# Small-level merges of a chunked delta rule: one 128x128 matmul per cell, or four column tiles of 32

### Which function is being tuned?

```python
def step(S, inp):
    qt, kt, vt, gt, bt = inp
    S = S * jnp.exp(gt)[..., None]
    err = jnp.einsum('bhk,bhkv->bhv', kt, S)
    delta = bt[..., None] * (vt - err)
    S = S + kt[..., None] * delta[:, :, None, :]
    ot = jnp.einsum('bhk,bhkv->bhv', qt, S)
    return (S, ot)
...
_, o = jax.lax.scan(step, S0, (tm(q), tm(k), tm(v), tm(g_eff), tm(beta)))
```

### What does the change do?

Each of the two merges of a small level is written as four matmuls per cell in place of one. Each of the four takes all 128 rows and 32 columns of the same spread operand as weights, and writes the 32 partitions of the bank that answer to these columns. The moving operand is the same (128 x 32) for all four. Nothing else differs: operands, waits, order, and the work of the other engines stay.

```diff
@@ merge_a
                     for t in range(CELLS):
-                        last = mm(bankY[:, t * NEAR:(t + 1) * NEAR], Bd[(SMALL * grp + l) % 2][:, t, :],
-                                  Tc[:, t, :] if l else near_eye[:, :])
+                        for j in range(NEARS):
+                            last = mm(bankY[near(j), t * NEAR:(t + 1) * NEAR], Bd[(SMALL * grp + l) % 2][:, t, near(j)],
+                                      Tc[:, t, :] if l else near_eye[:, :])
                     last.then_inc(Y_written, 1)
@@ merge_b
                     for t in range(CELLS):
-                        last = mm(bankD[:, t * NEAR:(t + 1) * NEAR], R[:, t, :], Ysb[:, t, :])
+                        for j in range(NEARS):
+                            last = mm(bankD[near(j), t * NEAR:(t + 1) * NEAR], R[:, t, near(j)], Ysb[:, t, :])
                     last.then_inc(D_written, 1)
```

### What did one profiled run look like?

The page is one execution under the profiler, slowest core; times in us unless marked ns, Lnnn a source line. Parts: engine busy times, 40 slices in busy tenths (PEclk is TensorE's granted clock), DMA queues, the critical chain, the costliest instruction groups (busy, mean ns, idle before and its releaser), DMA issues. The chain is left out here.

```text
span 1201.0 us, 22360 instructions; the slowest of 8 cores (1179.8 to 1201.0 us)
## 1 busy us (share of the span) xinstructions
PE 1077.5 (90%) x9132; PEld 815.2 (68%) x9146; DVE 520.3 (43%) x1095; ACT 469.3 (39%) x1203; POOL 325.5 (27%) x191
## 2 busy tenths in 40 slices
PE   5779999979989699989799879998499899997998
PEld 3259886679866498866799765555355566665665
DVE  5843234733337432347321222324688423334433
ACT  2563254552445532545522432112388243333111
POOL 0457141464314451414733220002570000000000
PEclk8775568965689755689755888999799999999999
DMA  4273112152122511110411003140372004000332
GB/s 111 90 212 106 53 37 71 64 155 67 61 56 68 139 67 52 37 70 3 145 65 57 1 10 123 53 121 8 109 202 105 1 1 146 1 1 1 97 109 65
DMA packets 56053, 88.19 MB, mean 73 GB/s; under 512 B 6320, under 2 KB 25104, under 8 KB 55952
## 3 DMA queue, kind: packets, MB, share of 16 engines
q1 hardware_dynamic: 55680, 86.50, 23.0%
q10 hardware_dynamic: 272, 0.26, 0.1%
HBM read 82.56 MB, written 4.19 MB: 72 GB/s over the span
## 5 line engine op out<-in xcount | busy, mean ns | idle before, releaser
L640 POOL TENSOR_TENSOR KQ<-KT,dec 128x2048 f32<-128x2048 f32 x28 | 132.3, 4725 | 122.9 <-PE bankQ L907 77.1
L907 PE MATMUL bankP<-XT,W 128*128 128x512 f32 x192 | 114.0, 725 | 20.1 <-DVE VT L1260 11.3
L907 PEld LDWEIGHTS bankD<-Ysb,R 128*128 128x128 f32 x512 | 97.9, 295 | 11.5 <-issue 8.7
L907 PE MATMUL bankY<-Tc,Bd 128*128 128x32 f32 x512 | 101.0, 374 | 0.0
L907 PEld LDWEIGHTS bankY<-Tc,Bd 128*128 128x128 f32 x512 | 98.9, 300 | 1.1
L907 PE MATMUL bankD<-Ysb,R 128*128 128x32 f32 x512 | 96.3, 364 | 2.3 <-DVE Ysb L1370 2.3
L789 ACT ACTIVATE R<-Rc 32x256 f32<-32x256 f32 (+1 forms) x80 | 36.9, 462 | 156.1 <-DVE Rc L1389 155.3
L907 PE MATMUL bankQ<-KQ 128*32 128x32 f32 (+2 forms) x2944 | 76.1, 244 | 23.4 <-issue 21.6
L907 PEld LDWEIGHTS bankQ<-KQ 128*32 128x32 f32 (+1 forms) x2944 | 69.4, 153 | 27.9 <-issue 24.5
L907 PEld LDWEIGHTS bankP<-XT,W 128*128 128x128 f32 x192 | 39.6, 228 | 61.9 <-issue 30.3
L1711 PE MATMUL e_bank_d<-e_dn,e_hT 128*128 128x256 f32 (+1 forms) x288 | 77.1, 398 | 0.0
(11 more groups left out here) (305 smaller groups left out, 2108.5 us busy)
## 6 DMA issues: line engine op xcount, KB each, us to landing
dec<-decay SPq DMA_DIRECT2D x144, 256.0 KB
e_gu<-in_L_ffn_gate_up SPq DMA_DIRECT2D x18, 368.0 KB, 3.1
e_gu<-in_L_ffn_gate_up SPq DMA_DIRECT2D x9, 512.0 KB, 3.9
e_dn<-in_L_ffn_down SPq DMA_DIRECT2D x36, 128.0 KB, 3.3
l_W<-in_L_ffn_kv_wT SPq DMA_DIRECT2D x8, 512.0 KB, 8.5
decay<-KQ SPq DMA_DIRECT2D x9, 256.0 KB, 2.0
W<-in_L_attn_Wv SPq DMA_DIRECT2D x4, 512.0 KB, 4.8
W<-in_L_attn_Wk SPq DMA_DIRECT2D x4, 512.0 KB, 6.1
```

The lines of the kernel that those rows point to most:

```text
L640: nc.gpsimd.tensor_tensor(KQ[k % 2][:, 0, :], KT[:, :], d, ALU.mult).then_inc(scaled, 1)
L907: return nc.tensor.matmul(out, lhsT, rhs, start=first, stop=last)
```

### What were the times without the change?

| | us |
|---|---|
| median of 3 runs | 1211.16 (1201.77 to 1223.2) |
| the profiled execution's own time | 1202.78 |
| its span on the slowest core (core 2) | 1201.0 |
| spans of the 8 cores | 1179.8 to 1201.0 |
| PE busy | 1077.5 (90%) |
| DVE busy | 520.3 (43%) |
| ACT busy | 469.3 (39%) |
| POOL busy | 325.5 (27%) |

### What did the forecast say?

The prediction took TensorE to be the limit in the merge levels, then instruction supply after the change. Saving 18 to 20 us a group, near 75 us, gave 1211 - 75 = 1136 us; prediction 1138 us, range 1075 to 1195 us.

### Faster or slower?

Run time went down by 6.3%.

The kernel takes 1129.03 us (median of 4 runs, 1128.39 to 1131.39) against 1207.42 us for the kernel before in the same comparison: ratio 0.9369, 95% interval 0.9318 to 0.942. By the medians it is 78 us faster, by the ratio 76 us. The forecast was 1138 us, 1075 to 1195 us. In some executions one die is granted a lower clock and the time is some per cent longer: all ratios and the times of the experiments leave these out, but the profiles of the two kernels with small decay loads and of the one with the first merge alone are of such executions.

A forecast was written before the change was run, and what follows sets the result against it.

The forecast's parts named there:

- The merges are on the path: Merge levels: merges follow each other with no idle between, so the arithmetic's fall of about 157 us all counts.
- The price of a stage: Each of 36 merge stages: 128 small matmuls take 1.94 us at the low clock, 68 us in all, from 225 us.
- What comes back: Merge levels: matmul records per group grow from about 800 to about 1650, 13 instruction packets, some 58 us per group.
- The forecast's 4 to 5 us: Merge levels: expected time for each instruction packet of 128 matmuls with their loads.
- The other engines bind little behind: Merge levels: VectorE and ScalarE need about 7 us per level, binding little behind the instruction supply.
- The strongest way to the other side: Merge levels: every packet takes 7 us, 12 us lost per group, end at 1259 us; slower by over 2%: 0.10.

The follow-up runs named there:

- the one with the first merge alone: Kernel before with only the first merge of each small level in four column tiles, the second as before; 1145.9 us, ratio 0.9464.

### Why was the prediction right, and what in it was luck?

The main cause: the change trades matmul time for waits for instructions, and half of the trade is won. Writing the two merges of each small level as four column tiles of 32 in place of one 128x128 matmul cut the merges' busy time from 225.4 to 66.3 us (159 us less). The waits before which the profile shows nothing that TensorE lacked but its next instruction (named "issue") rose from 21.6 to 107.5 us (86 us more). The span of the profiled executions fell by 74 us, and the median time by 78 us (1207.4 to 1129.0 us). The merges run in four sets of merge levels, one for each group of 16 cells; "the levels" below means these four stretches.

- **The merges are on the path.** The forecast said that the merges follow each other without idle time, so all of their time counts. The trace of the kernel before bears it out: TensorE was busy for 317.3 of the 319.7 us of the levels.
- **The price of a stage.** A stage is one merge of all 16 cells, 128 recorded matmuls after the change. The forecast took 1.94 us from another product of the same form. Measured were 1.92 us at the low clock (granted clock 0.50 to 0.52) and 1.30 us at the high one. The sum over 36 stages, 68 us forecast, came to 66.3 us; stages cut by a stop took longer than whole ones, and those at the high clock less than the price.
- **Why the form is cheap.** Four different column tiles work at once. At the low clock, with one tile of each cell alone, 32 matmuls took 1.92 us; with four different tiles, 128 took 1.92 us. With the same tile four times, 128 took 6.28 us (granted clock 0.59). The Trainium skill, "TensorEngine Tiling (Array Packing)", section "Key Properties", says that different tiles can load weights and multiply in parallel; these runs agree. Yet the kernel with the same tile four times was itself 4.8% faster than the kernel before, with a granted clock of 0.79 to 0.97 in its levels in place of 0.52 to 0.62. So a higher clock is a second way to shorter merges. The change does not depend on it: even at 1.92 us each its 36 stages would come to 69 us.
- **What comes back.** The forecast said that the instructions come in packets of about 128 matmuls with their loads, and that the levels of a group would need 13 of them and take 58 us. They took 58.5, 59.1, 58.8 and 55.8 us, which is 58.0 / 12.9 = 4.5 us a packet. That the number of instructions matters is shown, not only read from the trace: with two tiles of 64 (64 matmuls a stage) the kernel took 1097.6 us and waited for instructions for 41.8 us, though each stage was dearer (3.63 us at the low clock) and the granted clock about the same. With one tile in four, 32 matmuls a stage, it took 1051.1 us. By the ratios that is 76 us less than the changed kernel. How much of these 76 us is the added instructions and how much the clock, which was higher too (0.67 to 0.88 in the levels in place of 0.59 to 0.75), was not separated.
- **The size of 4.5 us a packet.** The forecast's 4 to 5 us did not follow from its rows. The two intervals between stops that it had read were 5.7 and 7.05 us; 5.7 us a packet would make 74 us a group, and the change would have gained some 23 us. That the lower figure came true is in part luck. The cause it gave, decay loads that fill the DMA engines, is right for the smaller part only. The DMA engines were busy for 0.71 and 0.52 of these two intervals and for 0.27 to 0.33 of the levels after the change, so on average they were not full. With loads cut to a sixteenth (share 0.04 to 0.05) the levels took 46 to 49 us, 3.7 us a packet, and waits for instructions fell from 107.5 to 67.9 us. What sets the rest was not tested.
- **The other engines bind little behind.** The forecast gave VectorE and ScalarE 7 us per level, and no row of it shows this term. With one tile in four, the waits for VectorE's scaled product rose to 15.0 us in all and the levels came down to 38 to 45 us per group, 7.5 to 9.1 us per level, with waits for instructions still among them. So the chain is no longer than that; its own length was not measured.
- **Two errors that cancelled.** The forecast counted 18 to 20 us a group, near 75 us in all. Its own terms, 79.9 us a group before and 58 us after, give 22 us a group and 88 us in all, and the levels did fall by 87.5 us. It had no term for the rest of the kernel, which grew by 13.4 us. Of this, 11.5 us came between the third and the fourth set of levels: the granted clock there was 0.82 in place of 0.93, the same 909 records were busy for 8.1 us longer, and waits for instructions were 3.9 us longer. In what state the clock leaves each set of levels stays unexplained. So the sum of 1136 us came within 7 us of the measured 1129 us by luck; 3.7 us of these 7 are the median it started from, 1211.2 us, where the later one was 1207.4 us.
- **The clock in the levels.** The sum left it out. It rose from 0.52 to 0.62 before to 0.59 to 0.75 after, and TensorE's other work there took 78 us (144.4 - 66.3) in place of 92 us (317.3 - 225.4). This hardly moved the forecast, which had the length of the levels from the packets and not from TensorE's busy time.
- **The strongest way to the other side**, 7 us for every packet and 1259 us, did not come: one packet in the third group took 6.8 us from stop to stop, but the mean was 4.5 us.

### What carries over to other kernels?

A narrow product is worth splitting into column tiles that run side by side, but count the instructions. Where a stage's matmuls last less than the fetch of its instructions (here 4.5 us for each 128 matmuls with their weight loads), a further split is paid in waits that the profile names "issue". Of the three splits measured here, two tiles of 64 (1097.6 us) beat four of 32 (1129.0 us) and one of 128 (1207.4 us). Look in the trace of before for the stretch that already has the density of the new one. Its stage time gave the one term of the sum well (1.94 us against 1.92 us); its stops gave the other only roughly (5.7 and 7.05 us a packet against 4.5 us).

### What did the runs show of the hardware that was not expected?

- 32 matmuls on one column tile and 128 on four took the same 1.92 us at the low clock; at the high clock it was 1.20 us against 1.30 us. The last three tiles are nearly free as long as the instructions are there.
- TensorE was busy for 85.63 of 85.63 us with one 128x128 matmul per cell at a granted clock of 0.52, and for 55.00 of 61.22 us with the same column tile four times per cell at 0.97. Being busy alone did not raise the clock; the form of the work went with it.
- With the decay loads cut and the DMA engines at a share of 0.04 in the levels, TensorE still stopped for instructions for 67.9 us in all.
